# A joined opening, attention and routing with filler matmuls in one graph-transformer layer kernel

## The edit

- Opening: the `dup` jobs go. The edge keys are transposed once on PE, written to DRAM, and read back spread over all partitions (`key_rows`); DVE compares them there, one unit of four columns behind each later low-part split. Only the identity part of the constants is waited for by PE, weight loads are issued after the second tile of `x`, and the planes are filled by DMA from one constant tile with the diagonal scattered. PE does transposes of the identity that nobody reads (`keep_turning`) ahead of the first real ones.
- Attention: four units are scored and masked inside the last projection, every sixth unit is normalized by ACT, the first half of the output projection (`out_part`) is interleaved with the last steps, and splits of the first four expert blocks follow the last turn.
- Routing: `slot1h_h` and `lane1h` are made by ACT in parts, `slot1h` and the gate table are reordered, the first expert's columns are split in two halves, other PSUM banks are used, and PE does matmuls that nobody reads (`keep_warm`) while it would wait.

```diff
+EARLY = 4
+SPLIT_STEP = 8
+AHEAD = 4
...
-    names = ["xT0", "xT1", "mq0", "dup0", "mq1", "dup1", "mk0", "dup2", "mk1", "dup3", "mv0", "dup4",
-             "mv1", "dup5", "lin", "v0", "mix0", "mix1", "mix2", "v1", "mT0", "mT1", "mo0", "mo1",
+    names = ["xT0", "xT1", "mq0", "mq1", "mk0", "mk1", "mv0", "mv1", "lin", "v0", "mix0", "mix1", "mix2", "v1", "mT0", "mT1", "mo0", "mo1",
              "q0", "q1", "v20", "v21", "k0", "k1", "q20", "q21", "k20", "k21", "att", "o0", "o1"]
...
+        def nth_split(s):
+
+            return s + 1 + (AHEAD if s >= jobs["o1"]["sub"] else 0)
+
+        def nth_expert_split(k):
+            return (jobs["o1"]["sub"] if k < AHEAD else SUBS) + k + 1
+
+        def unit_masked(u):
+            return jobs["k21"]["first"] + u + 1 if u < EARLY else att_free + u + 1
+
+        def normed_by_act(u):
+            return u % (2 * NT) == 2 * NT - 1
         elu_banks = []
 
...
+            def normed(u):
+                act.wait_ge(s_rv_a, u // 2 + 1)
+                nc.scalar.activation(pr[:, u % RING, :], pr[:, u % RING, :], ACT.Copy, scale=mx[:, 3, u:u + 1]).then_inc(s_pa, 1)
...
+                if 0 <= i - 1 < STEPS and normed_by_act(2 * i - 1):
+                    normed(2 * i - 1)
+                if i == SPLIT_STEP:
+                    split_out()
+                if i - 4 == STEPS - 1:
+                    act.wait_ge(s_t, 2 * STEPS)
+                    split_ahead()
...
                 for u in (2 * i, 2 * i + 1):
+                    if normed_by_act(u):
+                        continue
                     nc.gpsimd.tensor_scalar(pr[:, u % RING, :], pr[:, u % RING, :], mx[:, 3, u:u + 1], None, ALU.mult).then_inc(s_p, 1)
...
+        def scores(pe, i):
+            hp, n = i // NT, i % NT
+            if 2 * i < EARLY:
+                pe.wait_ge(s_free, jobs["k20"]["first"] + jobs["k20"]["banks"])
+            else:
+                pe.wait_ge(s_free, unit_masked(2 * i - 3))
+            for side in range(2):
+                r = head_rows(side)
+                nc.tensor.matmul(ps[(2 * i + side) % 4][:, 0:N], q2[r, hp, n * P:(n + 1) * P], k2[r, hp, :],
+                                 start=True, stop=True).then_inc(s_s, 1)
+
+        def attention_pe(pe, out_part):
 
             def turn(u):
-                pe.wait_ge(s_p, u + 1)
+                if normed_by_act(u):
+                    pe.wait_ge(s_pa, u // (2 * NT) + 1)
+                else:
+                    pe.wait_ge(s_p, u + 1 - u // (2 * NT))
                 if u >= 3:
                     pe.wait_ge((s_pto, s_pt)[u % 2], (u - 1) // 2)
                 for c in range(NT):
...
-            for i in range(STEPS + 5):
-                if i < STEPS:
-                    scores(i)
-                if 0 <= i - 4 < STEPS and (i - 4) % NT == NT - 1:
-                    values_of((i - 4) // NT)
-                if 0 <= i - 3 < STEPS:
+            for i in range(STEPS + 3):
+                if EARLY // 2 <= i < STEPS:
+                    scores(pe, i)
+                if i == 3:
+                    pe.wait_ge(s_free, att_free + EARLY)
+                if i >= 3:
                     turn(2 * (i - 3))
                     turn(2 * (i - 3) + 1)
+                if i == STEPS:
+                    values_of(PAIRS - 2)
+                if i < STEPS and i >= 4 and (i - 4) % NT == NT - 1:
+                    values_of((i - 4) // NT)
+                if i == STEPS:
+                    out_part(0, 1)
+                if i == STEPS + 1:
+                    out_part(1, 2)
+            out_part(2, 4)
+            values_of(PAIRS - 1)
+            out_part(4, DC)
 
         block = ctx.enter_context(nc.Block())
 
@@ -452,7 +509,7 @@
         wh_of = wh_x + [wh[:, r, :, :] for r in range(SUB)]
         wl_of = wl_x + [wl[:, r, :, :] for r in range(SUB)]
...
-            sp.wait_ge(s_const, 16 * N_CONST)
+            sp.wait_ge(s_x[NT - 2], 16)
...
+            def rows_of_keys(k):
+
+                g = GROUP * GROUPS[k]
+                pool.dma_start(key_rows[k % 3][:, :], key_dram[g * P:(g + GROUP) * P, :].rearrange("e o -> o e").to_broadcast([P, GROUP * P]))\
+                    .then_inc(s_rowk[k % 3], 16)
+
+            pool.wait_ge(s_keyc, 1)
+            pool.dma_start(key_dram.rearrange("(g p) o -> g (p o)", p=P), key_t[0:EC, :]).then_inc(s_keyd, 16)
+            pool.wait_ge(s_keyd, 16)
+            for k in range(3):
+                rows_of_keys(k)
+            pool.wait_ge(s_none, 1)
+            for m in range(2):
+                for t in range(NT):
+                    pool.dma_start(plane_rows[m][:, t, :], none[:, :]).then_inc(s_init, 16)
...
+            act.dma_start(call[:, 0:P], C["all"][:, 0:P]).then_inc(s_ident, 16)
+            act.dma_start(ei[:, :, :], edges).then_inc(s_edges, 16)
             act.dma_start(w4[:, 0, :], etw.to_broadcast([P, 4])).then_inc(s_const, 16)
+            act.wait_ge(s_x[NT - 1], 16)
+            act.dma_start(call[:, P:], C["all"][:, P:]).then_inc(s_const, 16)
             act.dma_start(col[:, :, :], cols).then_inc(s_const, 16)
...
+            act.wait_ge(s_token, 1)
+            act.wait_ge(s_in, 1)
+            for t in range(NT):
+                nc.scalar.activation(slot1h_h[:, t, :, :], inslot_h[:, t, :, :], ACT.Copy, scale=token[:, t:t + 1]).then_inc(s_1s, 1)
+            for t in range(NT):
+                act.wait_ge(s_1h, t + 1)
+                ks = slice(t * TOPK, (t + 1) * TOPK)
+                nc.scalar.activation(lane1h[:, ks, :], lane1h_h[:, ks, :], ACT.Copy).then_inc(s_lane, 1)
...
+            act.wait_ge(s_xT, 1)
+            nc.scalar.activation(xgTh[0][:, 0:4, :], x_banks[:, 0:4, :], ACT.Copy).then_inc(s_x0h, 1)
+            nc.scalar.activation(xgTh[0][:, 4:8, :], x_banks[:, 4:8, :], ACT.Copy).then_inc(s_xhi, 1)
...
+            def same_keys(u):
+
+                k, c = u // 4, u % 4
+                if c == 0:
+                    dve.wait_ge(s_rowk[k % 3], 16 * (k // 3 + 1))
+                for q in range(4 * c, 4 * c + 4):
+                    g = GROUP * GROUPS[k] + q
+                    link(nc.vector.scalar_tensor_tensor(junk[:, :], key_rows[k % 3][:, q * P:(q + 1) * P], ef[:, 3, g:g + 1],
+                                                        after[:, :], ALU.is_equal, ALU.mult, accum_out=dup[:, g:g + 1]))
+                if c == 3:
+                    gs = slice(GROUP * GROUPS[k], GROUP * GROUPS[k] + GROUP)
+                    nc.vector.scalar_tensor_tensor(idx[:, gs], dup[:, gs], FAR_EDGE, ef[:, 3, gs], ALU.mult, ALU.add).then_inc(s_idx, 1)
...
+                    if s >= jobs["mq1"]["sub_end"]:
+                        for u in range(units[0], min(units[0] + (2 if s == jobs["mk0"]["sub_end"] else 1), 4 * len(GROUPS))):
+                            same_keys(u)
+                            units[0] += 1
...
-            rlink(nc.vector.tensor_tensor(slot1h_h[:, :, :, :], inslot_h[:, :, :, :], four(token_h[:, :, None, None], SLOTS), ALU.mult))
+            nc.vector.tensor_tensor(inslot_h[:, :, :, :], four(iota_h[:, None, None, 0:SLOTS], SLOTS), four(slot_h[:, :, :, None], SLOTS),
+                                    ALU.is_equal).then_inc(s_in, 1)
...
+            nc.vector.tensor_tensor(slot1h[:, :, :, :], inslot_h[:, :, :, :], four(m8[:, :, 0:TOPK, None], SLOTS), ALU.mult).then_inc(s_gate, 1)
...
-            for k in range(6, 8):
-                split_expert(k, 0)
-            x_lo(1, 0)
+            dve.wait_ge(s_x0h, 1)
+            nc.vector.tensor_tensor(xgTl[0][:, 0:4, :], x_banks[:, 0:4, :], xgTh[0][:, 0:4, :].bitcast(F32), ALU.subtract).then_inc(s_x0l, 1)
+            dve.wait_ge(s_xhi, 1)
+            nc.vector.tensor_tensor(xgTl[0][:, 4:8, :], x_banks[:, 4:8, :], xgTh[0][:, 4:8, :].bitcast(F32), ALU.subtract).then_inc(s_xlo, 1)
+            dve.wait_ge(s_r, NT + 4)
+            nc.vector.tensor_copy(tabf[:, :], ps[6][:, 0:SLOTS]).then_inc(s_gate, 1)
...
+            def keep_turning(count):
+
+                for _ in range(count):
+                    nc.tensor.transpose(ps[7][:, 0:P], ident, ident)
+
+            def keep_warm(count):
+
+                for _ in range(count):
+                    nc.tensor.matmul(ps[0][:, :], ones_h, after_h[:, None, :].to_broadcast([P, 4, P]), start=True, stop=True)
...
+            pe.wait_ge(s_ident, 16)
+
+            def out_part(i0, i1):
+
+                j = jobs["o0"]
+                for i in range(i0, i1):
+                    s = j["sub"] + i // 2
+                    if i == 0:
+                        pe.wait_ge(s_free, j["free"] + att_units)
+                    pe.wait_ge(s_o, i + 1)
+                    pe.wait_ge(s_lo, nth_split(s))
+                    for b in range(NT):
+                        bs = slice(b * P, (b + 1) * P)
+                        last = mm3(ps[4 * j["set"] + b][:, :], mbh[:, i, bs], mbl[:, i, bs], wh[:, s % SUB, i % 2, :], wl[:, s % SUB, i % 2, :],
+                                   i == 0, i == DC - 1)
```

(126 more changed lines are left out.)

156 lines of the change are left out of this document (65 added, 91 removed).

## What the kernel has to compute

```python
xn = _layernorm(x)                                  # x: 384 x 1024, float32
# branch 1: attention over a graph of 12288 edges (the last of equal edges sets the mask)
q, k, v = xn @ wq.T + bq, xn @ wk.T + bk, xn @ wv.T + bv
q2, k2, v2 = (t @ w.T + b for each, split into 16 heads of 64)
mask = full(-inf); mask[src, dst] = softplus(etw)[edge_type - 1]; empty diagonal = softplus(etw)[3]
attn = softmax(q2 @ k2.T / 8 + mask); gnn = (attn @ v2) @ wo.T + bo
# branch 2: linear attention, elu(q)+1 and elu(k)+1, 16 heads
mix = (qf @ (kf.T @ v) / denom) @ wo.T + bo
x = x + gnn + mix
# 32 experts, the 4 best of sigmoid(_layernorm(x) @ expert_sel.T) for each token
out = x + sum over the chosen experts of gate * relu(xt @ keys[e]) @ values[e]
```

## The kernel as it stood

| what | us |
|---|---|
| median of 3 runs (lowest to highest) | 960.46 (959.93 to 962.93) |
| the profiled execution's own time | 962.8 |
| its span in the trace | 960.6 |

### Profiler output for the unedited kernel

One profiled execution on the slowest core, in us unless ns is written; L12 is line 12 of the kernel. 1 busy time (PEld: TensorE's weight loads), 2 busy tenths in 40 slices (PEclk: granted clock), 3 DMA queues, 4 the chain that ended last, 5 costly groups with the idle time before them and its releaser, 6 DMA issues.

```text
span 960.6 us, 13957 instructions
## 1 busy us (share of the span) xinstructions
PE 887.3 (92%) x4482; PEld 749.9 (78%) x4482; DVE 663.0 (69%) x1050; ACT 530.2 (55%) x686; POOL 335.1 (35%) x292
## 2 busy tenths in 40 slices
PE   2789999999999999898984899999999999999993
PEld 2788889988989999644774788878888888888882
DVE  6676766653343544567387599979888899988880
ACT  3244421242322422467232388878888888888870
POOL 0703444454442000299101113433334344443331
PEclk9999999999999999999995699999999999999997
DMA  7423332223335333200282499999999999999941
GB/s 305 167 88 138 132 132 89 88 90 131 132 133 181 118 109 124 88 1 1 88 321 117 161 327 362 363 319 355 358 362 367 365 364 366 364 358 365 365 138 21
DMA packets 40453, 203.00 MB, mean 211 GB/s; under 512 B 12880, under 2 KB 13136, under 8 KB 18400
## 3 DMA queue, kind: packets, MB, share of 16 engines
q1 hardware_dynamic: 26496, 186.66, 51.8%
q0 software_dynamic: 13200, 15.03, 6.4%
q10 hardware_dynamic: 720, 0.83, 0.2%
HBM read 203.33 MB, written 21.15 MB: 234 GB/s over the span
## 4 chain that ended last, share of the span: by engine, by line
PE 67%; DMA 13%; POOL 7%; DVE 7%; issue 2%; ACT 2%; ACTq 0%; POOLq 0%; DVEq 0%; SPq 0%
PE ps L1103 20%; PE ps L1105 20%; PE ps L1104 20%; POOL pr L389 6%; DMA out_dram<-ysb,pcol 3%; DMA xg<-xt_dram,gcol 2%; DMA raw_x<-in_values 2%; DMA raw_x<-in_keys 2%; DMA out_dram<-etmp,pcol 2%; PE ps L1286 2%; PE ps L1133 1%; PE ps L1217 1%; PE ps L1292 1%; DMA c_all<-in_c_all 1%; POOL out_dram L574 1%
## 5 line engine op out<-in xcount | busy, mean ns | idle before, releaser
L632 ACT ACTIVATE wh<-raw 128x1024 fp32r<-128x1024 f32 x88 | 93.1, 1061 | 253.0 <-PE ps L1105 242.2
L788 DVE TENSOR_TENSOR wl<-raw,wh 128x1024 fp32r<-128x1024 f32 x88 | 110.7, 1263 | 156.8 <-ACT wh L632 156.4
L547 POOL DMA_INDIRECT plane<-code,idx x96 | 101.1, 1053 | 124.0 <-DMA plane<-code,idx 86.3
L1103 PE MATMUL ps<-wh_x,hTh 128*128 128x512 f32 x248 | 103.3, 416 | 0.0
L1103 PE MATMUL ps<-wh,xgTh 128*128 128x512 f32 x248 | 98.2, 396 | 0.0
L1105 PE MATMUL ps<-wh_x,hTl 128*128 128x512 f32 x248 | 98.2, 396 | 0.0
L1104 PE MATMUL ps<-wl,xgTh 128*128 128x512 f32 x248 | 97.9, 395 | 0.0
L1105 PE MATMUL ps<-wh,xgTl 128*128 128x512 f32 x248 | 97.8, 394 | 0.0
L1104 PE MATMUL ps<-wl_x,hTh 128*128 128x512 f32 x248 | 97.6, 393 | 0.0
L389 POOL TENSOR_SCALAR pr<-pr,mx 128x384 f32<-128x384 f32 x48 | 58.7, 1238 | 100.9 <-DVE mx L358 100.9
L1103 PE MATMUL ps<-xnh,wh 128*128 128x384 f32 x256 | 87.5, 342 | 2.7 <-issue 2.7
(11 more groups left out here) (221 smaller groups left out, 2031.2 us busy)
## 6 DMA issues: line engine op xcount, KB each, us to landing
raw<-in_keys SPq DMA_DIRECT2D x34, 1024.0 KB, 11.4
raw_x<-in_values SPq DMA_DIRECT2D x34, 1024.0 KB, 12.3
raw_x<-in_keys SPq DMA_DIRECT2D x30, 1024.0 KB, 12.2
raw<-in_values SPq DMA_DIRECT2D x30, 1024.0 KB, 12.5
raw<-in_w_v SPq DMA_DIRECT2D x8, 1024.0 KB, 4.8
raw<-in_w_q SPq DMA_DIRECT2D x8, 1024.0 KB, 4.9
raw<-in_w_k SPq DMA_DIRECT2D x8, 1024.0 KB, 4.8
raw<-in_w_mq SPq DMA_DIRECT2D x4, 1024.0 KB, 7.8
```

The costliest lines, as they stand in the source:

```text
L547: nc.gpsimd.indirect_dma_start(plane[m], bass.IndirectOffsetOnAxis(idx[:, g:g + 1].bitcast(U32), 0), code[:, g:g + 1], None, bounds_check= ...
L632: nc.scalar.activation(wh[:, s % SUB], raw[:, c % RAW, 2 * (s % 2):2 * (s % 2) + 2, :], ACT.Copy)\
L788: nc.vector.tensor_tensor(wl[:, s % SUB], raw[:, (s // 2) % RAW, 2 * (s % 2):2 * (s % 2) + 2, :], wh[:, s % SUB].bitcast(F32), ALU.subtrac ...
L1103: nc.tensor.matmul(o, ah, bh_, start=start, stop=False)
```

## Forecast, written ahead of the run

The prediction took PE as the limit through the projections and the expert loop. Opening 24, attention 8.5, interleaving 4 and routing 14 us summed to 50 us less, giving 910 us, range 896 to 926 us.

## On the chip

Change in run time: -3.8%.

The changed kernel takes 924.62 us (median of 4 runs, 922.66 to 926.53) against 960.81 us, a ratio of 0.962 with a 95% interval of 0.9593 to 0.9648. That is 36.2 us less. The profiled execution took 922.66 us, with a span of 920.8 us. It is the fastest of the four, and the profiled execution of before (962.8 us) one of the slowest, so the two traces lie 39.8 us apart, 3.6 us more than the medians.

The account below looks back on a forecast made before the run.

Parts of the forecast that it names:

- Opening: Up to the last projection: removed key transposes, ended PE waits and an earlier first projection matmul give 24 us.
- The lower clock: In the opening: PE matmuls run at the lower clock after its waits cost some 3 us more, to be saved.
- VectorE's key comparisons: In the opening: they share VectorE's time with the splits, so 24 us is taken instead of 27.
- Attention: In attention: 40 instead of 48 units on GpSimd, 52 us instead of 58.7, give 6 to 7 us; early scores 2.
- early scores: In attention: four units scored early give 2 us.
- Interleaving: From GpSimd's end at 460.6 us to the first output matmul at 464.05 us, PE can now work: 4 us.
- Routing: Up to the first expert matmul: splits off VectorE's path, a shorter table path and the clock give 14 us.
- the splits: In routing: expert splits of 4.63 us leave VectorE's path to the last normalization, giving 4 us.
- the shorter table path: In routing, from the last normalization to the first expert matmul: it saves about 6 us.
- the clock: In routing, from the last normalization to the first expert matmul: the clock, 0.56 to 0.61 before, gives about 4 us.
- The expert loop: At the end of the kernel: PE is the limit there, so earlier savings come off the end almost whole.
- The forecast's rival: Edge scatters, some 200 us serial, start 100 us later and end near 405 us: about 962 us; slower had chance 0.02.

## Afterwards

### Why the direction was right, and the gain 14 us smaller than forecast

The prediction gave 910 us with a range of 896 to 926 us, a gain of 50 us. Measured were 924.62 us and 36.2 us, just inside the range.

The main cause of the gain is what it said: TensorE is the limit ahead of the expert loop, and work and waits were taken off it. Of the 39.8 us between the two profiled executions, 21.4 us were gained by the end of the last projection. With only the 96 key transposes' worth of work put back on TensorE, that point moved from 376.7 to 386.7 us (by 8.7 us, counted from the first projection matmul) and the gain over the kernel before fell from 36.2 to 25.0 us. Beside it went two waits of 4.9 and 4.3 us, and the first projection matmul came at 17.98 instead of 21.50 us.

Step by step, in the profiled executions:

- Opening, forecast 24 us: 21.4 us. That holds 1.6 us of score matmuls which the change moves into this stage, so it is 23 us on equal work. The lower clock went too, as forecast: 1.00 was granted from 18 to 100 us, where it had been 0.92 up to 60 us and 0.96 behind; its price was not measured apart. The forecast left 3 us for VectorE's key comparisons. Three new waits of TensorE on VectorE, 1.9, 1.4 and 1.2 us, stand there; the 1.4 us went when GpSimd's bias adds were moved, the other two stayed. The one of 1.9 us lies ahead of the linear-attention product, where a group of key transposes had stood.
- Attention, forecast 6 to 7 us for fewer units on GpSimd and 2 us for early scores: from the end of the last projection to GpSimd's last unit 62.6 us became 54.2, 8.3 us. The sum holds, its two terms do not: with all 48 units back on GpSimd, and the early scores kept, it was 58.9 us, so the fewer units gave 4.6 us and the rest 3.7. The 1.6 us of early scores are moved and not saved, as TensorE does them ahead of this stage. The reason it is not more is TensorE: from 402 to 424 us scores, transposes and value matmuls follow each other without a gap at 2.35 us a step. With all 48 units back on GpSimd the kernel lost 3.5 us, not the 9.9 us of eight units.
- Interleaving, forecast 4 us: TensorE was to work in the gap between GpSimd's end at 460.6 us and the first output matmul at 464.05 us. This step failed. TensorE was not idle there: the chain of before has 0.56 us of transposes and 2.16 us of value matmuls in that gap, which are still to be done:

  ```profile
  460.65 0.56 PE ps L406 x3
  461.24 0.57 DVE pT L365
  461.89 2.16 PE ps L417 x12
  ```

  From GpSimd's last unit to the end of the output projection it was 37.1 us before and 36.4 us after; with the output projection put back behind attention, attention and output projection together took 1.1 us more. For both, 12.5 us had been forecast and 9.1 were measured, 99.7 to 90.6 us.
- Routing, forecast 14 us (4 for the splits, 6 for the shorter table path, 4 for the clock): 11.0 us. To the last normalization 3.4 us were gained, so the step of the splits nearly holds. From there to the last token's choice of experts it was another 3.4 us: the logits took 7.5 us from first to last at a clock of 1.00, and 13.0 us at 0.50 before. Without the unused matmuls they still took 7.5 us, and in three kernels with them about 10, so this is not their gain. Behind the choice of experts 4.3 us were gained, and the term that was too large is the table path, with the rest of the clock. With the gate table off the path the gather of the first expert's rows ends last: it takes 4.35 us, and TensorE is at its lower clock again, 0.50 from 492 to 496 us, when the rows land, so their transposes took 1.97 us, as they had before (1.95 us). The unused matmuls are worth less than the stage's gain: without any of them the way from the end of the output projection to the transposes of the first expert block's result took 41.1 us, and 37.5 to 39.1 us in six kernels that have them.
- The expert loop was taken as a constant. It grew by 1.7 us, net. One slot took 19.2 us instead of 12.5: VectorE had no gap from 503 to 531 us, since the change puts two splits behind the first expert's columns, GpSimd's first scatter took 6.92 us instead of 1.64, the gather behind it was late, and TensorE waited 4.2 us and then ran at half clock. With those two splits put back ahead, the scatter took 1.64 us, the slot 12.4 us, the loop 419.2 us instead of 423.7, and the gain rose from 36.2 to 40.2 us. The kernel before had lost about 4.5 us to two longer slots (16.5 and 13.0 us) later in its loop; why is not settled.

The stages sum to 39.8 us. Against a forecast of 50.5 us the opening is short by 2.6 us, attention and output projection by 3.4, the routing by 3.0, and the loop by 1.7. The remaining 3.6 us to the medians are the spread of executions and are not explained. All these sizes missed the same way, and the time lies inside the range by only 1.4 us.

The forecast's rival, a scatter chain that starts 100 us too late, did not come up: the scatters ran from 80.1 to 302.6 us (82.4 to 298.8 us before), and no wait for the mask is among the changed kernel's waits.

GpSimd and VectorE held each other up in both directions: three of VectorE's operations took 2.3 to 2.4 us beside GpSimd's bias adds, the length of one add (2.4 us), and 0.27 us with the adds moved; and GpSimd's scatter took 6.92 us inside VectorE's unbroken run. The Trainium skill, "SBUF — State Buffer", section "Who interferes with whom", says that the two share a pair of ports, that a VectorE instruction with two inputs in SBUF contends with a GpSimd instruction that reads SBUF, and, of VectorE's 2-port mode, that whoever issues first has the pair for the whole instruction and "the other **fully blocks** (not throttle)". By that rule, the trace agrees for the adds; which of the two cases each operation was is not shown. The same section of the Trainium skill reports a case in which two-input operations of VectorE (`tensor_tensor`) did not stall GpSimd's DMA. Here the run consists mostly of such operations, of some 1.2 us, and the scatter was stalled, so the measurement decides.

### What to carry to other kernels

Before counting a gap on the chain as free time of the limiting engine, add up what that engine has to do in the whole stage: TensorE's own work from the last projection to the end of the output projection was, at the times of single steps in the changed kernel's chain, 24 x 0.85 + 24 x 0.81 + 8 x 2.08 + 144 x 0.2335 = 90 us of 99.7, so by this estimate no reordering inside that stage could give more than about 10 us. When one engine is relieved, ask which engine is next and by how much: 2.45 us a step became 2.35. And when splits are moved behind a start to shorten it, look at who needs the gaps that they had left: one unbroken run of VectorE cost a late gather and a slot of 6.7 us more.

### What the runs showed of the hardware

- GpSimd's indirect scatter was held up by an unbroken run of VectorE: it took 6.92 us inside the run, and 1.64 us with 0.6 us of gaps in 4 us, made by moving two splits ahead, at the same DMA load (0.98 and 0.97).
- The lower clock came back while PE was mostly busy, with small waits: in the changed kernel's routing PE was granted 1.00 from 484 to 488 us, 0.82 from 488 to 492 and 0.50 from 492 to 496, though it was busy 3.5, 3.6 and 3.7 us of each 4. Without the unused matmuls it was granted 0.50 from 480 to 504 us, so they shortened the low stretch, but they did not keep the clock up through the wait for the gather.
